# A selective state-space layer on one core: the start of chunk 0 with one warm-up matmul less and another order on TensorE

### Which function is being tuned?

```python
xr, gate = jnp.split(x @ W_in.T, 2, axis=-1)          # x (8, 512, 256), inner size 512
xr = xr + t_emb[:, None, :]
xc = silu(causal_depthwise_conv4(xr, W_conv) + b_conv)
xn = (xc - mean) / sqrt(var + 1e-05) * ln_g + ln_b
Bm, Cm, dt = jnp.split(xn @ W_xproj.T, 3, axis=-1)    # 16 states each
dt = jnp.tanh(dt @ W_dt.T + b_dt) * 0.01
Ad = 1.0 + dt * -jnp.tanh(A_log)
Bd = Bm * jnp.minimum(norm(xn), 1.0)
def step(h, inputs):                                  # 512 steps, h (8, 16, 512)
    ad, bd, xt, ct = inputs
    h = jnp.clip(h * ad[:, :, None] + bd[:, :, None] * xt[:, None, :], -10.0, 10.0)
    return h, jnp.einsum('bd,bdh->bh', ct, h)
y = ys + D * xn
out = x + y * silu(gate) @ W_out.T
```

### What was edited?

Chunk 0's warm-up has two matmuls instead of three. `first_products` (the products of steps 0 to 3) is issued right after `row_coef(0, 0)`, ahead of tap 3 of chunk 1's convolution and of the two waits that stand before that tap. The two pairs of `second_products` (steps 4 and 5, steps 6 and 7) now stand before and after `project(0, 2)`, where both stood after it. Nothing else is changed.

```diff
             pe.wait_ge(s_zero, 1)
-            for n in range(3):
+            for n in range(2):
                 pe.matmul(py[1][:, :], h[:, 7, 0:128], h[:, 7, :], start=True, stop=True)
             first_project(0, 0)
             pe.wait_ge(s_first, FIRST)
...
             token_coef(0, 0)
             conv(0, 1, 2)
             row_coef(0, 0)
+            first_products(0, 0)
             pe.wait_ge(s_parts, 96)
             pe.wait_ge(s_zero, 4)
             conv(0, 1, 3)
-            first_products(0, 0)
             pe.wait_ge(s_dd, 1)
             skip(0, 0)
+            second_products(0, 0, 0)
             project(0, 2)
-            second_products(0, 0, 0)
             second_products(0, 0, 2)
             turn_xhat(0, 1, py[1])
             y_group(0, 0, 0)
```

### What did one profiled run look like?

One profiled execution on the slowest core, in us unless ns is written; L12 is line 12 of the kernel. 1 busy time (PEld: TensorE's weight loads), 2 busy tenths in 40 slices (PEclk: granted clock), 3 DMA queues, 4 the chain that ended last, 5 costly groups with the idle time before them and its releaser, 6 DMA issues.

```text
span 663.1 us, 16699 instructions
## 1 busy us (share of the span) xinstructions
PE 632.5 (95%) x4475; PEld 425.1 (64%) x4475; DVE 645.4 (97%) x2119; ACT 541.6 (82%) x1373; POOL 126.9 (19%) x195
## 2 busy tenths in 40 slices
PE   9999999999999999999999999999999999999878
PEld 6766667666667666667666667666667666666533
DVE  6699999999999999999999999999999999999996
ACT  3598988888888888888888888888898888898662
POOL 0112211212211212220221220221221121221100
PEclk9999999999999999999999999999999999999689
DMA  5367667867667876667776667875666776665780
GB/s 149 120 178 216 175 182 203 227 177 191 179 174 214 214 196 180 182 173 204 214 203 188 178 174 192 214 229 176 173 178 181 212 229 186 175 185 161 203 221 16
DMA packets 74089, 123.00 MB, mean 185 GB/s; under 512 B 8336, under 2 KB 20904, under 8 KB 74040
## 3 DMA queue, kind: packets, MB, share of 16 engines
q1 hardware_dynamic: 74048, 122.57, 67.2%
HBM read 109.92 MB, written 12.58 MB: 185 GB/s over the span
## 4 chain that ended last, share of the span: by engine, by line
DVE 84%; issue 8%; PE 6%; ACT 1%; DVEq 0%; ACTq 0%
DVE pre L687 55%; DVE h L695 27%; DVE yg L703 3%; PE py L614 1%; PE pc L388 1%; PE pg L348 1%; PE pc L358 1%; PE pv L536 0%; PE py L501 0%; PE pv L570 0%; ACT xv L912 0%; PE pg L513 0%; PE pg L370 0%; PE py L553 0%; ACT xnT L854 0%
## 5 line engine op out<-in xcount | busy, mean ns | idle before, releaser
L687 DVE SCALAR_TENSOR_TENSOR pre<-h,ad,xv 128x256 f32<-128x256 f32 x760 | 331.0, 475 | 0.2
L912 ACT ACTIVATE xv<-xv,bc 128x512 f32<-128x512 f32 x380 | 269.4, 748 | 18.8 <-DMA xv<-xn_scratch 18.7
L695 DVE TENSOR_SCALAR h<-pre 128x256 f32<-128x256 f32 x1024 | 248.4, 283 | 0.0
L358 PEld LDWEIGHTS pc<-diag,xr 128*128 128x128 f32 x992 | 122.7, 192 | 26.9 <-issue 25.2
L358 PE MATMUL pc<-diag,xr 128*128 128x128 f32 x992 | 136.0, 280 | 0.1
L501 PE MATMUL py<-h,cw 128*32 128x512 f32 x992 | 133.0, 608 | 3.2 <-DVE h L695 3.2
L687 DVE SCALAR_TENSOR_TENSOR pre<-h,ad,pv 128x256 f32<-128x256 f32 x264 | 114.2, 473 | 2.9 <-PE pv L452 2.7
L1073 POOL TENSOR_SCALAR ad<-th,acol 128x16 f32<-128x16 f32 x32 | 33.5, 1046 | 204.2 <-ACT th L884 165.7
L348 PEld LDWEIGHTS pg<-xt,win 128*128 128x128 f32 x496 | 57.7, 191 | 22.8 <-issue 22.8
L348 PE MATMUL pg<-xt,win 128*128 128x128 f32 x496 | 63.5, 281 | 0.0
L513 PE MATMUL pg<-wgate,xtb 128*128 128x512 f32 x128 | 63.5, 618 | 0.0
(11 more groups left out here) (127 smaller groups left out, 742.1 us busy)
## 6 DMA issues: line engine op xcount, KB each, us to landing
xv<-xn_scratch SPq DMA_DIRECT2D x380, 256.0 KB, 4.5
xn_scratch<-xn SPq DMA_DIRECT2D x32, 256.0 KB, 2.0
xt<-in_xT SPq DMA_DIRECT2D x32, 128.0 KB, 3.7
xtb<-in_xT SPq DMA_DIRECT2D x32, 128.0 KB, 4.5
out<-fin SPq DMA_DIRECT2D x32, 128.0 KB, 4.2
win<-in_w_in SPq DMA_DIRECT2D x1, 512.0 KB, 3.7
wgate<-in_w_gate SPq DMA_DIRECT2D x1, 512.0 KB, 3.7
wout<-in_w_out SPq DMA_DIRECT2D x1, 512.0 KB, 4.8
```

The lines of the kernel that those rows point to most:

```text
L358: pe.matmul(pc[:, 128 * m:128 * m + 128], xr[k % 2][:, m, 32 * n:32 * n + 128], diag[:, n, m, :], start=(n == 0 and m == 0), stop=False)
L687: dve.scalar_tensor_tensor(out=pre[:, half], in0=h[:, (s - 1) % 8, half], scalar=ad[k % 2][:, s:s + 1], in1=v[:, half], op0=ALU.mult, op1= ...
L695: dve.tensor_scalar(h[:, s % 8, half], pre[:, half], -CLIP, CLIP, ALU.max, ALU.min).then_inc(s_h[e], 1)
L912: act.activation(xv[j][:, n, :], xv[j][:, n, :], ACT.Copy, scale=bc[j][:, s:s + 1]).then_inc(s_v, 1)
```

### How long did it take before?

| | |
|---|---|
| time, median of 3 runs | 665.4 us (665.11 to 665.87) |
| the profiled execution's own time | 665.08 us |
| its span in the trace | 663.1 us |
| VectorE busy | 645.4 us (97%) |
| TensorE (PE) busy | 632.5 us (95%) |
| ScalarE (ACT) busy | 541.6 us (82%) |
| chain that ended last | VectorE 84%, issue 8%, TensorE 6%, ScalarE 1% |
| first recurrence instruction (L687) starts | 25.05 us |
| load of `win` issued | 1.18 us |

### What happened to the run time?

The edit hardly moved the run time (-0.24%).

The changed kernel takes 663.72 us (median of 7, 662.96 to 664.07), the kernel before, run beside it, 665.11 us (7 runs, 664.24 to 666.10). The ratio is 0.9976, 95% interval 0.9964 to 0.9987: 0.24% faster, and the interval reaches from 0.13% to 0.36%. The profiled execution took 663.89 us, with a span of 661.9 us (663.1 before).

The account below looks back on a forecast made before the run. VectorE was taken to bound the kernel, so an earlier first recurrence step counts. From 665.4 us, 1.0 for the third warm-up and 0.5 for the order came off: 663.9 us, range 663.2 to 665.2.

Parts of the forecast that it names:

- The bound: Whole kernel: VectorE sets the time; from 25.05 us, the first recurrence step, it hardly stops.
- the first step's shift: Start of VectorE's recurrence: it comes earlier, and nearly all of that reaches the end, 1.5 us in all.
- the first term: Head of chunk 0: without the third warm-up, projection and first convolution end 1.0 us earlier.
- The order of the products: Chunk 0's first products: TensorE waits for xn instead of running the last tap first, starting the product 0.5 us earlier.
- the moment of the clock: Head, chunk 0's projection: TensorE speeds up about 7.45 us, after about 10.5 of 16 records from 5.11.
- What was taken off for later waits: Chunk 1's products: they end about 0.2 us before VectorE needs them, 0.6 spare before; nothing taken off.
- The way to a slower kernel: First convolution: with less warm-up the clock rises only after it, its 3.6 us double, giving about 667.5 us.

### Why was the prediction right?

The prediction was 663.9 us (663.2 to 665.2), 1.5 us under 665.4, from two terms: 1.0 us for the third warm-up and 0.5 us for the first products ahead of the last taps. Measured were 663.72 us against 665.11, a ratio of 0.9976 (0.9964 to 0.9987). The bound and the first step's shift were right; that the first term came out near its size is in part luck, as its account missed.

**The main cause.** VectorE's recurrence starts earlier, and VectorE then runs almost without a stop to the end. In the two traces its first instruction moves from 25.05 to 23.55 us, by 1.50 us, and the span from 663.1 to 661.9 us. Of the 1.50 us, 1.09 arise before ScalarE reads the first convolution (14.23 to 13.14 us), most of it together with a fast clock that came earlier (before 5 us instead of after 6.9 us), and 0.41 between there and the first step.

**VectorE as the bound: right.** From its first step on, VectorE's work took 632.35 us before and 632.57 after. With four warm-ups in the new order the first step came 1.7 us later, at 25.24, and the rest was again 632.6 us.

**The order of the products: right in its mechanism, its term mis-sized.** It was predicted that TensorE, instead of running the last tap first, would wait for `xn` and start the product about 0.5 us earlier. In the five traces with the new order (the changed kernel, and it with three or four warm-ups, with the later pairs together, or with the loads of `cols` and `win` exchanged) the distance from the first convolution to the first step is 10.41 to 10.42 us; in the three with the old order it is 10.82 to 10.84. That is 0.41 us. But the new order alone, with three warm-ups, made the kernel 0.16% faster (interval 0.04 to 0.28), about 1.1 us (0.5 us by the medians). The prediction saw that the old order's wait of TensorE, 0.77 us ahead of the later products, would be filled, and gave it no worth. In two of the three traces with the old order TensorE's granted clock fell to 0.50, which is 1.2 instead of 2.4 GHz, for about 3.4 us soon after that wait; its transposes came late, ScalarE's scaled rows too, and VectorE waited 0.8 us before step 12. In the kernel before, run a second time, the traced execution took 665.92 us, and its recurrence took 633.41 us instead of 632.35. In none of the five traces of the new order did the clock fall there. That the wait makes the clock fall was not tested by itself, and in the third trace with the old order the same 0.77 us wait was followed by no fall. The Trainium skill, page "TensorE: Matmul & The Clock Gate", Part 1, says that idling sends the array's clock back to 1.2 GHz. The level agrees, 0.50 granted; but the idling that the page speaks of is longer than the 0.77 to 0.79 us here, after which TensorE was busy again, and the traces decide.

**The third warm-up: the size came out right, partly by luck; the account of it was wrong.** The prediction had `win` landing at 4.9 us, the projection starting at 5.1 at the slow clock, the clock rising at 7.45 as in the kernel before, and TensorE alone setting the end of the convolution, 1.0 us earlier. The head gained 1.09 us, by another way. `win` landed near 5.5 us and TensorE waited 0.53 us for it; the clock was already fast, and the projection ran from 5.50 to 7.56 us; then TensorE waited 0.69 us for ScalarE, which could copy the projection only after four diagonals made from `cols`, landed at 6.38. So what the third warm-up costs depends on the clock. With two warm-ups the first convolution ended 5.67 us after `cols` landed. With three it ended after 5.95 us where the clock rose during the third (all but 0.28 us of it is then hidden behind `cols` and ScalarE), and after 7.5 and 6.9 us in the two traces of the kernel before, where the clock rose after it and TensorE's own work set the end (13.14 and 13.06 us). Against the trace with three warm-ups and the early clock, where ScalarE reads the first convolution at 13.24 us, the changed kernel's 13.14 is only 0.10 us earlier: most of the 1.09 us goes with the moment of the clock. With the third warm-up alone taken away, in the old order, the kernel was 0.12% faster (0.01 to 0.23), about 0.8 us (0.3 us by the medians).

The step that failed is thus the moment of the clock. The same page and part say that the moment at which the clock is released differs from run to run of one kernel; the three traces with three warm-ups, whose instructions are the same up to the first convolution, agree: the clock rose during the third warm-up in one (a record of 593 ns) and after 6.9 us in two. In the changed kernel a warm-up record of 811 ns, where the others took 1061 or more, shows it before 5 us. The two traces compared are therefore not only two kernels but also two moments of the clock.

**What was taken off for later waits: nothing, and 0.2 us were given back.** Predicted was that the products of chunk 1 would end 0.2 us before VectorE needs them, where 0.6 us were spare, and so that nothing is lost. They end at 42.40 and VectorE takes them at 42.77, 0.37 us to spare. The margin that went below zero was another: ScalarE's scaled row for step 12 came about 0.1 us late. The other 0.1 us is not traced to a wait. A second pair of products left behind the projection would have cost more: VectorE waited 0.44 us before step 4, and 0.37 us of it reached the end.

**The way to a slower kernel did not come about here.** It was that with less warm-up TensorE stays slow through the first convolution, 667.5 us. With the loads of `cols` and `win` exchanged something like it did happen: TensorE idled 1.71 us after two warm-ups, projection records took 421 ns instead of 275, the recurrence started at 26.89 us, and the kernel took 0.16% more than before (0.02 to 0.29; 666.65 against 664.61 us in medians, 667.25 in the traced execution). So the risk was real. In the three traces with two warm-ups and `win` on time TensorE waited for it 0.53 us at most, and the clock had risen by the projection's second record.

**What stays open.** How often the clock rises late with two or with three warm-ups was not counted: no trace shows two warm-ups with `win` on time and a late clock. The times hint at how much hangs on it. Of 68 executions of the kernel before that ran with the experiments, 35 have a span of 661.6 to 662.6 us and 33 one of 663.1 to 664.1; both of its traces (663.1 and 664.1 us) belong to the longer group, and no trace shows what the shorter does otherwise. All seven executions of the changed kernel have 661.2 to 662.3 us; they took 662.96 to 664.07 us, and the two shortest of the seven runs of the kernel before beside them 664.24 and 664.30. So much of the measured gain may lie in long executions that the changed kernel avoids. That the moment of the clock separates the groups would fit the traces, but is not shown. So how the measured 0.24% divides on average between head and order is known only within the intervals of the two parts, 0.12% and 0.16%, whose sum exceeds the whole.

### What carries over to other kernels?

Warm-up matmuls on an engine that still waits for its first load are free only as long as what follows them still waits for something else; count them against the landing times of all inputs, and at the slow clock. Here a third warm-up ended at 6.3 us, after `win` had landed at 5.1, and cost only 0.28 us, because `cols` and ScalarE's work on it came later still. Order work so that the bounding engine's first input comes first, then look at what that does to the next input: here the second pair of products had to move too. In a short head one trace is one draw: the moment of the clock and the landing of the loads moved it by more than the change's smaller term, while the distance between two events after the head repeated within 0.02 us.

### What did the runs show of the hardware?

- The clock's rise, with the first matmul at 1.45 us in all eight traces, came before 5 us in two of the traces with two warm-ups (records of 811 and 957 ns). With three warm-ups and the same instructions up to there it came during the third in one trace (a record of 593 ns) and after 6.9 us in two. In the head the granted clock reads 1.00 in every stretch even where records take 1061 ns; only the durations show the slow clock there.
- The clock fell in mid-kernel after TensorE had waited just 0.8 us and then run products of 32 rows, and it stayed at half for about 3.4 us although TensorE was busy throughout. In a third trace with the same wait it did not fall.
- `win`, 512 KB, took 3.5 to 4.3 us to land in seven executions with the same issue time, and `cols` behind it 3.8 to 4.7 us.
